# A token's two experts from eight-largest instructions instead of masks and a softmax

## The diff under test

The maximum and its index come from two VectorE instructions. `max` gives the eight largest of a row of 8 logits in falling order (`top`), `max_index` their positions (`topi`); each takes one tile, so four of each are issued. The first two positions are the two experts. They are cast to fp32 (`ex`), and one comparison each with the numbers 0 to 7 gives the one-hot rows. `gt_` is now the second logit minus the first, 4 columns instead of 32; with its exponential e the first weight is 1/(1+e), and the stored difference is (e-1)/(1+e). All of this up to the one-hot rows and their sum stands in `route_a`; `route_b` keeps the token numbers, offsets and weights, and waits for the exponential only for the weights. The 1e-9 clip and the softmax sum are gone. The constant `C_REV` (8 to 1) becomes `C_EXP` (0 to 7).

```diff
         lg = sb("lg", [P, BT, E2])
-        gt_ = sb("gt_", [P, BT, E2])
+        top = sb("top", [P, BT, E2])
+        topi = sb("topi", [P, BT, E2], U32)
+        ex = sb("ex", [P, 2, BT])
+        gt_ = sb("gt_", [P, BT])
@@ route_a
                 after()
-                step(v.tensor_reduce(rs[:, 0, :], lg[:], AX.X, ALU.max))
-                after()
-                v.tensor_tensor(gt_[:], lg[:], bc(rs[:, 0, :]), ALU.subtract).then_inc(route_shift, 1)
-
-            def first_of_max(src, mx, rank, onehot, onehot_b):
...
-            def route_b(blk):
-
-                dve.wait_ge(route_exp, blk + 1)
+                for j in range(BT):
+                    step(v.max(out=top[:, j, :], in_=lg[:, j, :]))
+                after()
+                for j in range(BT):
+                    step(v.max_index(out=topi[:, j, :], in_max=top[:, j, :], in_values=lg[:, j, :]))
+                v.tensor_tensor(gt_[:], top[:, :, 1], top[:, :, 0], ALU.subtract).then_inc(route_shift, 1)
+                after()
+                step(v.tensor_copy(ex[:], topi[:, :, 0:2].rearrange("p t k -> p k t")))
+                after()
                 o = tiles(oh, blk)
-                ob = tiles(ohb, blk)
-                step(v.tensor_reduce(rs[:, 1, :], gt_[:], AX.X, ALU.add))
-                after()
-                step(v.reciprocal(rs[:, 2, :], rs[:, 1, :]))
-                after()
-                step(v.tensor_tensor(gt_[:], gt_[:], bc(rs[:, 2, :]), ALU.mult))
-                after()
-                first_of_max(gt_[:], rs[:, 3, :], rs[:, 4, :], o[:, :, 0:E2], ob[:, :, 0:E2])
-                step(v.scalar_tensor_tensor(lg[:], o[:, :, 0:E2], -BIG, lg[:], ALU.mult, ALU.add))
-                after()
-                first_of_max(lg[:], rs[:, 5, :], rs[:, 6, :], o[:, :, E2:2 * E2], ob[:, :, E2:2 * E2])
-
+                expert = c_sb[:, None, C_EXP:C_EXP + E2].broadcast_to([P, BT, E2])
+                for out_ in (tiles(ohb, blk), o):
+                    for k in range(2):
+                        a = step(v.tensor_tensor(out_[:, :, k * E2:(k + 1) * E2], expert, bc(ex[:, k, :]), ALU.is_equal))
+                after(a)
                 if blk == 0:
                     dve.wait_ge(v_ones, 1)
                 v.tensor_reduce(chose[:], o.rearrange("p t e -> p e t"), AX.X, ALU.add).then_inc(onehot_ready, 1)
...
-                step(v.tensor_tensor(rt[:, 2], gt_[:], o[:, :, E2:2 * E2], ALU.mult))
...
+            def route_b(blk):
+
                 tail = tiles(h3r, blk)
                 v.tensor_copy(tail[:, :, D], tiles(c_sb[:, C_TOK:C_TOK + TILES], blk))
-                v.tensor_tensor(tail[:, :, D + 1], rs[:, 3, :], rs[:, 9, :], ALU.mult)
-                step(v.tensor_tensor(rs[:, 8, :], rs[:, 7, :], rs[:, 3, :], ALU.subtract))
...
+                for k, length in ((0, LINE1), (1, LINE2)):
+                    v.tensor_scalar(tiles(exps, blk)[:, :, k], ex[:, k, :], float(length), None, ALU.mult)
+                dve.wait_ge(route_exp, blk + 1)
+                step(v.tensor_scalar(rs[:], gt_[:], 1.0, None, ALU.add))
+                after()
+                step(v.reciprocal(tail[:, :, D + 1], rs[:]))
+                after()
+                step(v.scalar_tensor_tensor(tail[:, :, D + 2], gt_[:], -1.0, tail[:, :, D + 1], ALU.add, ALU.mult))
                 after()
```

More of the change, by code:

```diff
@@ L62 @@
 N_SMALL = 36
-C_ID, C_TRI, C_BD, C_COS, C_SIN, C_REV, C_TOK, C_SLOT, C_TRASH = 0, 128, 256, 400, 464, 528, 536, 552, 556
+C_ID, C_TRI, C_BD, C_COS, C_SIN, C_EXP, C_TOK, C_SLOT, C_TRASH = 0, 128, 256, 400, 464, 528, 536, 552, 556
 N_CONST = C_TRASH + E2 * BT
@@ L147, in block_kernel @@
         lg = sb("lg", [P, BT, E2])
-        gt_ = sb("gt_", [P, BT, E2])
+        top = sb("top", [P, BT, E2])
+        topi = sb("topi", [P, BT, E2], U32)
+        ex = sb("ex", [P, 2, BT])
+        gt_ = sb("gt_", [P, BT])
         rt = sb("rt", [P, 4, BT, E2])
-        rs = sb("rs", [P, 10, BT])
+        rs = sb("rs", [P, BT])
         oh = sb("oh", [P, TILES, 2 * E2])
@@ L970, in first_of_max @@
+                v.tensor_tensor(gt_[:], top[:, :, 1], top[:, :, 0], ALU.subtract).then_inc(route_shift, 1)
                 after()
-                step(v.tensor_tensor(rt[:, 0], src, bc(mx), ALU.is_equal))
+                step(v.tensor_copy(ex[:], topi[:, :, 0:2].rearrange("p t k -> p k t")))
                 after()
-                step(v.tensor_tensor(rt[:, 1], rt[:, 0], rev, ALU.mult))
-                after()
-                step(v.tensor_reduce(rank, rt[:, 1], AX.X, ALU.max))
-                after()
@@ L977, in first_of_max @@
-                v.tensor_tensor(onehot_b, rt[:, 1], bc(rank), ALU.is_equal)
-                step(v.tensor_tensor(onehot, rt[:, 1], bc(rank), ALU.is_equal))
-                after()
-            def route_b(blk):
-                dve.wait_ge(route_exp, blk + 1)
-                o = tiles(oh, blk)
-                ob = tiles(ohb, blk)
-                step(v.tensor_reduce(rs[:, 1, :], gt_[:], AX.X, ALU.add))
-                after()
-                step(v.reciprocal(rs[:, 2, :], rs[:, 1, :]))
-                after()
-                step(v.tensor_tensor(gt_[:], gt_[:], bc(rs[:, 2, :]), ALU.mult))
-                after()
-                first_of_max(gt_[:], rs[:, 3, :], rs[:, 4, :], o[:, :, 0:E2], ob[:, :, 0:E2])
-                step(v.scalar_tensor_tensor(lg[:], o[:, :, 0:E2], -BIG, lg[:], ALU.mult, ALU.add))
-                after()
-                first_of_max(lg[:], rs[:, 5, :], rs[:, 6, :], o[:, :, E2:2 * E2], ob[:, :, E2:2 * E2])
+                o = tiles(oh, blk)
@@ L1002, in route_b @@
                     v.tensor_tensor(before[:, blk + 1, :], before[:, blk, :], chose[:], ALU.add)
-                step(v.tensor_tensor(rt[:, 2], gt_[:], o[:, :, E2:2 * E2], ALU.mult))
[L1005 to L1013, removed]
+            def route_b(blk):
                 tail = tiles(h3r, blk)
                 v.tensor_copy(tail[:, :, D], tiles(c_sb[:, C_TOK:C_TOK + TILES], blk))
-                v.tensor_tensor(tail[:, :, D + 1], rs[:, 3, :], rs[:, 9, :], ALU.mult)
-                step(v.tensor_tensor(rs[:, 8, :], rs[:, 7, :], rs[:, 3, :], ALU.subtract))
-                for k, rsrc, length in ((0, 4, LINE1), (1, 6, LINE2)):
-                    v.tensor_scalar(tiles(exps, blk)[:, :, k], rs[:, rsrc, :], -float(length), float(E2 * length),
-                                    ALU.mult, ALU.add)
+                for k, length in ((0, LINE1), (1, LINE2)):
+                    v.tensor_scalar(tiles(exps, blk)[:, :, k], ex[:, k, :], float(length), None, ALU.mult)
+                dve.wait_ge(route_exp, blk + 1)
+                step(v.tensor_scalar(rs[:], gt_[:], 1.0, None, ALU.add))
                 after()
-                step(v.tensor_tensor(tail[:, :, D + 2], rs[:, 8, :], rs[:, 9, :], ALU.mult))
+                step(v.reciprocal(tail[:, :, D + 1], rs[:]))
+                after()
+                step(v.scalar_tensor_tensor(tail[:, :, D + 2], gt_[:], -1.0, tail[:, :, D + 1], ALU.add, ALU.mult))
                 after()
@@ L1534 @@
     const[:, C_SIN:C_SIN + TPB * DH] = sin.reshape(P, -1)
-    const[:, C_REV:C_REV + E2] = E2 - np.arange(E2)
+    const[:, C_EXP:C_EXP + E2] = np.arange(E2)
     const[:, C_TOK:C_TOK + TILES] = np.arange(TILES) * P + i[:, None] + 1
```

2 lines of the change are left out of this document (removed).

## The program it belongs to

```python
logits = tokens @ wg                                 # 2048 x 8
gates = softmax(logits)
idx1 = argmax(gates);  idx2 = argmax(logits without idx1)
g1, g2 = gates[idx1], gates[idx2]
denom = clip(g1 + g2, 1e-9, None);  g1, g2 = g1 / denom, g2 / denom
loc1 = cumsum(mask1) - mask1                         # place of the token in its expert's list
loc2 = cumsum(mask2) - mask2 + sum(mask1)            # second choices behind all first ones
keep = loc < C                                       # C = 512 rows for each expert
h = gelu(disp @ w_gate); eo = h @ w_down             # disp: the rows gathered by expert
out = g1 * keep1 * eo[idx1, loc1] + g2 * keep2 * eo[idx2, loc2]
```

## The kernel as it stood

| | us |
|---|---|
| median of 3 runs | 373.05 (373.0 to 373.94) |
| profiled execution, its time | 374.51 |
| its span | 372.5 |
| TensorE busy / VectorE busy / ScalarE busy / GpSimd busy | 275.3 / 233.6 / 148.1 / 127.1 |
| span of LAST's routing on VectorE, first copy to first step of `route_c` | 267.58 to 273.79 |

### Profiler output for the unedited kernel

The page is one execution under the profiler, slowest core; times in us unless marked ns, Lnnn a source line. Parts: engine busy times, 40 slices in busy tenths (PEclk is TensorE's granted clock), DMA queues, the critical chain, the costliest instruction groups (busy, mean ns, idle before and its releaser), DMA issues.

```text
span 372.5 us, 4896 instructions
## 1 busy us (share of the span) xinstructions
PE 275.3 (74%) x1586; PEld 214.7 (58%) x1586; DVE 233.6 (63%) x694; ACT 148.1 (40%) x278; POOL 127.1 (34%) x149
## 2 busy tenths in 40 slices
PE   1847557849599899998999899994303899999400
PEld 1423233426567577776887798884202589989400
DVE  2469999969869879598577726749450432342116
ACT  3650452447724457153463636450200454351100
POOL 3101270264100230313020472153748116466733
PEclk9996976976899999999999999999555599999955
DMA  7993003000200000000000010000104634211175
GB/s 221 405 387 161 1 1 114 0 0 0 91 24 2 0 1 3 1 2 0 2 0 1 2 52 7 4 29 31 43 30 131 172 96 129 66 35 44 55 198 147
DMA packets 18312, 25.01 MB, mean 67 GB/s; under 512 B 2032, under 2 KB 14448, under 8 KB 17520
## 3 DMA queue, kind: packets, MB, share of 16 engines
q1 hardware_dynamic: 16240, 20.46, 16.9%
q0 software_dynamic: 2048, 4.25, 3.4%
HBM read 15.16 MB, written 11.68 MB: 72 GB/s over the span
## 4 chain that ended last, share of the span: by engine, by line
PE 50%; DVE 26%; issue 7%; ACT 6%; DMA 5%; POOL 4%; SPq 1%; DVEq 0%; ACTq 0%; POOLq 0%
PE ps L1202 46%; DVE nd L850 3%; DVE qp L838 3%; DVE kv L829 2%; PE ps L1223 2%; POOL line L399 2%; DVE acc L927 2%; DMA wmod_sb<-in_wmod 1%; ACT hid L579 1%; DMA wide<-chosen 1%; DVE st L715 1%; DMA phi<-line 1%; PE ps L1466 1%; POOL rstd L365 1%; DVE phi L811 1%
## 5 line engine op out<-in xcount | busy, mean ns | idle before, releaser
L1202 PE MATMUL ps<-w_sb,hid 128*128 128x128 f32 x512 | 59.9, 276 | 0.7 <-DVE acc L927 0.7
L1202 PEld LDWEIGHTS ps<-w_sb,hid 128*128 128x128 f32 x512 | 58.7, 192 | 1.9 <-DVE acc L927 0.9
L579 ACT ACTIVATE hid<-ps,s_sb 128x512 f32<-128x512 f32 x64 | 43.1, 684 | 27.7 <-PE ps L1202 26.9
L1202 PE MATMUL ps<-kv,c_sb 128*128 128x512 f32 (+1 forms) x96 | 41.7, 547 | 6.0 <-DVE qp L838 5.0
L399 POOL DMA_INDIRECT line<-h3r,dest_i x32 | 31.3, 978 | 23.3 <-DVE dest_i L1045 14.6
L1202 PE MATMUL ps<-h2h,w1h 128*128 128x512 f32 x80 | 37.1, 463 | 0.5 <-ACT hid L579 0.3
L1202 PE MATMUL ps<-h2l,w1h 128*128 128x512 f32 x80 | 32.4, 405 | 0.0
L1202 PE MATMUL ps<-h2h,w1l 128*128 128x512 f32 x80 | 32.2, 403 | 0.0
L1202 PEld LDWEIGHTS ps<-wd_sb,hid 128*128 128x128 f32 x256 | 29.7, 192 | 0.8 <-ACT hid L270 0.2
L1202 PE MATMUL ps<-wd_sb,hid 128*128 128x128 f32 x256 | 30.0, 275 | 0.0
L1202 PEld LDWEIGHTS ps<-kv,c_sb 128*128 128x128 f32 x96 | 18.3, 213 | 18.7 <-issue 17.0
(11 more groups left out here) (199 smaller groups left out, 530.7 us busy)
## 6 DMA issues: line engine op xcount, KB each, us to landing
line<-wuh SPq DMA_DIRECT2D x8, 262.0 KB, 13.3
line<-line SPq DMA_DIRECT2D x8, 262.0 KB, 3.2
phi<-line SPq DMA_DIRECT2D x8, 262.0 KB, 3.1
wd_sb<-in_w_down SPq DMA_DIRECT2D x1, 2048.0 KB, 12.3
chosen<-wuh SPq DMA_DIRECT2D x4, 512.0 KB, 11.3
wst<-in_w_up SPq DMA_DIRECT2D x2, 1024.0 KB, 5.6
wide<-chosen SPq DMA_DIRECT2D x8, 256.0 KB, 4.6
x_sb<-in_x SPq DMA_DIRECT2D x4, 256.0 KB, 6.9
```

The lines of the kernel that those rows point to most:

```text
L579: a_.activation(hid[:, e % 2, u % FC, :], ps[:, B_UP[u % 2], :], ACT.Silu, bias=s_sb[:, c:c + 1]).then_inc(hid_ready, 1)
L1202: return m.matmul(o, l, r, start=start, stop=stop)
```

## On the chip

Run time went down by 1.1%.

The changed kernel takes 369.98 us as the median of 9 runs (367.6 to 372.32), the kernel before beside it 373.94 (373.0 to 375.16, 9 runs). The ratio is 0.9894, with a 95% interval of 0.9866 to 0.9922: 4.0 us faster, between 2.9 and 5.0. Forecast were 3.62 us. Counted from the 373.94 of these runs that is 370.3; the 369.4 on record counts from the 373.05 of the three runs that were shown.

What follows compares the result with a forecast made beforehand. VectorE's routing was taken to bound the late chain, after TensorE up to 248 us. Gains 2.84 + 0.78 = 3.62 us took 374.51 to 370.89, or 369.4 us from the 373.05 median; range 368.0 to 371.5.

Steps and rivals of the forecast that it cites:

- The place: Routing runs four times; the first two lie under TensorE's work, so savings count only in block 2 and the last block.
- LAST, 2.84 forecast: Last block's routing, logits copy to route_c: 6.21 us falls to 3.37, VectorE staying last; gain 2.84 us.
- wide bounds: Assumed start intervals in the last block's routing: MAX 0.08 to 0.22 us, MAX_INDEX 0.08 to 0.44; gain 3.18 to 1.44.
- positions end shortly ahead of VectorE: Last block's routing: TensorE's positions end at 3.21 us, 0.16 before VectorE is ready, so VectorE stays last.
- the exponential is covered: Last block's routing: ScalarE's exponential is done by 1.8 us, VectorE asks at 2.76; cost nothing, uncovered some 0.3.
- Block 2, 0.78 forecast: Last expert's second addition, behind block 2's routing, ends at 255.27 instead of 256.05 us; TensorE is late next; gain 0.78.
- Blocks 0 and 1, 0: Routing of the first two blocks: longer route_a and saved route_b are covered by TensorE's downs; gain counted as 0.
- GpSimd, 4.19 at most: Before the last block's first scatter: at most 0.78 + 3.41 = 4.19 us can be gained before GpSimd is the bound.
- Rival 1: Routing on VectorE: every instruction costs a full step, waiting or not; gain 2.42, 370.6 us; chance 0.17.
- Rivals 3 and 4: New routing instructions several times dearer, 373 us, chance 0.08; or VectorE blocked, the eight taking 8.9, 382.1 us, chance 0.05.
- Rival 2: TensorE's half clock behind the scatters returns at another time: 1.4 us either way, 368.0 to 370.8; chance 0.12.

Runs made afterwards that it cites:

- the instructions alone: The kernel before, with MAX and MAX_INDEX working on the finished softmax in the old place, in all blocks: 371.95 us, ratio 0.9928.
- block 2 alone: The kernel before, with the new routing only in block 2 and the old one in all other blocks: 372.23 us, ratio 0.9935.

## Review

### Why the prediction was right

**The place.** The step that decided was to price the routing only where VectorE comes last: in LAST and in block 2. Single blocks show it: 2.97 us on LAST's stage and 0.71 on block 2's, and no change of time for blocks 0 and 1.

**LAST, 2.84 forecast, 2.99 measured.** Of the parts, MAX was put 0.10 apart with 0.51 for the four; they took 0.41 (268.27 to 268.68). MAX_INDEX was 0.73, and took 0.68 (268.68 to 269.36): the price of 0.15 held almost to the hundredth, and the trace has two instructions for each. The Trainium skill (VectorE: DVE Perf Modes, section on two Vector instructions with no wait between them) counts it so, and the trace agrees. Cast 0.21, comparisons 0.56 against 0.55, sum 0.30 and tail 0.84 against 0.85 repeat the steps of the earlier trace rows. The sum was thus 0.15 too long, by the two unseen prices. These were picks between wide bounds, under which the gain could have been 1.44 to 3.18; that they came so close is in part luck, and MAX, which starts every 0.07 us, even lies under its low bound of 0.08. That positions end shortly ahead of VectorE (0.16 forecast, 0.15 measured) and that the exponential is covered came out as worked.

**Block 2, 0.78 forecast, 0.71 measured.** The forecast let the addition start 0.04 behind TensorE; it started 0.11 behind (249.02 + 7.39 = 256.41 to 256.52). That TensorE is late next is the 2.44 us of idle.

**Blocks 0 and 1, 0.** The addition in block 0 was expected some 0.2 late, and was not: it starts 2.50 us after block 0's copy of the logits, and 2.49 before. But its 1.86 us of idle are used up, so a longer `route_a` would have delayed it.

**GpSimd, 4.19 at most.** Its idle ahead of LAST's first scatter was to be about 0.8 and is 0.74; with MAX and MAX_INDEX left out it falls to 0.30, and 0.6 of the 1.05 that VectorE saves are lost.

**Rival 1** (every instruction a full step) is out by the rows of MAX8 and of the comparisons, which do not wait and start 0.07 to 0.11 apart. **Rivals 3 and 4** are out by the same rows: the eight took 1.09 us together, not 4. **Rival 2**, the clock, was real: the stage was 6.03 and 4.56 us in two profiles of the changed kernel, inside the 1.4 either way that widened the range; the 3.30 of the instructions alone lie outside it. Of the 3.98 us between these two profiled executions (372.32 and 368.34) the stage makes 1.47 and the start of block 2's copy 2.97; the runs lie up to 4.7 us apart. The sum has the clock at 0. That the measured 4.0 us lie over the 3.70 of the stages is not more than the interval; the runs with block 2 alone suggest that the clock has a part in it, and it stays open how large.

What the sum did not have is the change between executions ahead of the routing. In the profile before the modulation weights landed 4.92 us after issue, in the profile after 5.96, and block 2's copy came 1.18 us later, of which the landing accounts for 1.04. The chains of waits, before and then changed, in order of time:

```profile
2.71 4.92 DMA wmod_sb<-in_wmod
```

```profile
2.71 5.96 DMA wmod_sb<-in_wmod
```

This does not come from the change: in the second profile of the changed kernel the weights landed after 3.84 us and block 2's copy came at 246.23. The last stage, where reading the results back took 3.84 to 5.88 us in the fourteen profiles, is another such term. That the 369.4 on record lies 0.6 from the measured 369.98 is luck in part, too: the gain was 0.3 larger than forecast, and the kernel before 0.9 slower than in the three runs it was counted from.

### What to carry to other kernels

Price a shortened chain only where its engine ends the wait, and ask right away what is late next and by how much: here TensorE capped one gain at 0.7 us and GpSimd would have capped the other at 0.4 more. On a chain of tiny VectorE instructions count the ones that wait for the one before, not the columns; here taking the softmax off the path and shortening the weights behind it was worth more than the special instructions. Where a gain of one per cent is at stake, compare stages of two traces, since input, output and the half clock move the whole by as much.

### What the runs showed of the hardware

- MAX_INDEX shows up as MATCH_VALUE_LOAD (0.07 to 0.09 us) and FIND_INDEX8 (0.16), 0.14 to 0.15 together when they follow each other; four MAX of 8 columns run in 0.37.
- Four-column work can be held up like wide work. Beside GpSimd's additions VectorE's two offsets of 4 columns took 1.36 us, and the difference of the weights 0.97, where LAST shows 0.31 and 0.17. The rows of VectorE, and then of GpSimd, in block 1 of the changed kernel:

```profile
229.03 1.36 DVE L992 TENSOR_SCALAR exps<-ex 128x4 f32<-128x4 f32 x2
...
230.71 0.97 DVE L998 SCALAR_TENSOR_TENSOR h3r<-gt_,h3r 128x4 f32<-128x4 f32 x1
```

```profile
229.00 1.29 POOL L393 TENSOR_TENSOR acc<-acc,modb 128x512 f32<-128x512 f32 x1 [4.80 <-DVE acc L930]
230.37 1.28 POOL L394 TENSOR_TENSOR x_sb<-acc,x_sb 128x512 f32<-128x512 f32 x1
```

- In one profile of the changed kernel TensorE's clock was up at 286 us, behind the 18 idle products, and at 1.2 GHz again at 290, after TensorE had waited for rows between. In two profiles of the same kernel its return came 5.9 and 2.8 us behind the second transposes. With more idle products, begun earlier, the stage was 3.30 to 3.37 in all four traces; without them it was that short in one of ten. What decides that in a run stays open here.
